# Two attention layers over 32 graphs: the order in which each stage's waits are written

**Profile.** The page is one execution under the profiler, slowest core; times in us unless marked ns, Lnnn a source line. Parts: engine busy times, 40 slices in busy tenths (PEclk is TensorE's granted clock), DMA queues, the critical chain, the costliest instruction groups (busy, mean ns, idle before and its releaser), DMA issues.

```text
span 1521.5 us, 43109 instructions
## 1 busy us (share of the span) xinstructions
PE 1442.9 (95%) x13312; PEld 1199.4 (79%) x13312; DVE 1299.4 (85%) x4358; ACT 1197.5 (79%) x3913; POOL 1283.5 (84%) x1674
## 2 busy tenths in 40 slices
PE   5999999999999999999999999999999999999995
PEld 5778787887887887888888878878888878878884
DVE  5888888889888888888888888888888888888883
ACT  5887787887787877888878878877887878878883
POOL 4888888888888888888888888888888888988984
PEclk9999999999999999999999999999999999999997
DMA  5645546546545555556456455465465465564453
GB/s 180 150 98 132 136 121 143 138 119 143 141 124 142 130 129 140 128 132 147 120 141 140 120 138 142 114 145 139 118 146 137 117 141 138 129 151 120 109 134 108
DMA packets 116389, 202.34 MB, mean 133 GB/s; under 512 B 30656, under 2 KB 83392, under 8 KB 116160
## 3 DMA queue, kind: packets, MB, share of 16 engines
q1 hardware_dynamic: 99840, 179.92, 48.8%
q10 hardware_dynamic: 16320, 19.66, 4.3%
HBM read 51.64 MB, written 13.63 MB: 43 GB/s over the span
## 4 chain that ended last, share of the span: by engine, by line
PE 47%; DVE 15%; SPq 12%; issue 8%; POOL 6%; ACT 6%; DMA 5%; DVEq 0%; POOLq 0%; ACTq 0%
PE misc_bank L704 22%; SPq L231 11%; PE values_bank L663 7%; DVE neg L532 7%; PE score_bank L641 6%; PE misc_bank L735 5%; DMA moved<-blocks 4%; PE misc_bank L684 3%; PE probT_bank L653 3%; DVE stats L495 3%; ACT prob L412 2%; POOL headsT_low L334 2%; ACT normed L429 2%; POOL inv_dev L302 2%; DVE blocks L545 2%
## 5 line engine op out<-in xcount | busy, mean ns | idle before, releaser
L412 ACT ACTIVATE prob<-neg,guard 128x256 f32<-128x256 f32 x1536 | 761.0, 498 | 87.6 <-PE probT_bank L653 50.2
L532 DVE CUSTOM_DVE_ANT_0 neg<-score_bank,bias 128x256 f32<-128x256 f32 x1536 | 557.9, 416 | 46.5 <-PE score_bank L641 44.1
L317 POOL TENSOR_TENSOR half<-neg 128x256 f32<-128x256 f32 x768 | 551.4, 740 | 37.7 <-DVE guard L532 26.7
L545 DVE STREAM_TRANSPOSE blocks<-prob 128x1024 f32<-128x1024 f32 x256 | 318.4, 1244 | 80.9 <-ACT prob L412 59.9
L412 ACT ACTIVATION_READ_ACCUMULATOR prob<-neg,guard 128x1 f32 x1536 | 290.5, 189 | 0.0
L324 POOL TENSOR_TENSOR half<-half 128x512 f32<-128x512 f32 x192 | 247.7, 1290 | 18.7 <-POOL half L317 0.4
L334 POOL TENSOR_TENSOR headsT_low<-headsT,headsT_high 128x512 fp32r<-128x512 f32 (+1 forms) x128 | 129.0, 1008 | 116.6 <-ACT headsT_high L452 116.6
L641 PE MATMUL score_bank<-qk 32*128 32x256 f32 x3072 | 220.0, 400 | 5.4 <-DVE guard L532 5.4
L641 PEld LDWEIGHTS score_bank<-qk 32*128 32x128 f32 x3072 | 138.8, 184 | 45.1 <-issue 32.5
L653 PE MATMUL probT_bank<-identity,prob 128*128 128x128 f32 x1024 | 158.0, 277 | 2.1 <-ACT probT L423 1.2
L423 ACT ACTIVATE probT<-probT_bank 128x512 f32<-128x512 f32 x256 | 148.2, 579 | 11.7 <-PE probT_bank L653 11.5
(11 more groups left out here) (89 smaller groups left out, 3625.3 us busy)
## 6 DMA issues: line engine op xcount, KB each, us to landing
moved<-blocks SPq DMA_DIRECT2D x1024, 128.0 KB, 2.5
sharesT<-share_dram SPq DMA_DIRECT2D x256, 96.0 KB, 2.5
out<-rows SPq DMA_DIRECT2D x32, 384.0 KB, 3.0
rows<-x ACTq DMA_DIRECT2D x30, 384.0 KB, 3.1
bias<-adj ACTq DMA_DIRECT2D x30, 256.0 KB, 3.8
share_dram<-share_rows SPq DMA_DIRECT2D x64, 16.0 KB
rows<-x SPq DMA_DIRECT2D x2, 384.0 KB, 6.1
neg<-w0q SPq DMA_DIRECT2D x1, 576.0 KB, 5.6
```

The lines of the kernel that those rows point to most:

```text
L317: nc.gpsimd.tensor_tensor(half[:, step % GROUP, :, :], n[:, :, 0:N // 2], n[:, :, N // 2:N], ALU.add).then_inc(half_done, 1)
L412: nc.scalar.activation(prob[:, (u.k * HEADS + step) % PROB, q, :], neg[:, step % NEG, q, :], ACT.Exp, scale=-1.0, bias=guard[u.k % 2][:, s ...
L532: nc.vector.tensor_tensor_reduce(out=neg[:, step % NEG, q, :], in0=score_bank[step % GROUP][:, q * N:(q + 1) * N], in1=bias[u.t % GRAPHS][ ...
L545: nc.vector.transpose(blocks[:, :, pair * n:(pair + 1) * n].rearrange("p a (b i) -> p b a i", i=HEAD), prob[:, at:at + PAIR, :, :].rearran ...
```

**Timings so far.**

| what | before |
|---|---|
| time, median of 3 runs | 1526.56 us |
| the profiled execution's own time | 1523.32 us |
| its span | 1521.5 us |
| granted TensorE clock, mean | 0.99 |
| TensorE matmul busy | 1442.9 us (95%) |
| VectorE busy | 1299.4 us (85%) |
| GpSimd busy | 1283.5 us (84%) |
| ScalarE busy | 1197.5 us (79%) |
| chain that ended last | PE 47%, DVE 15%, SPq 12%, issue 8%, POOL 6%, ACT 6%, DMA 5% |

**Computes.**

```python
def layer(x, bias, Wq, Wk, Wv, bv, Wo, bo):        # 32 graphs, 256 nodes, hidden 384, 12 heads of 32
    h = jnp.maximum(_layernorm(x, axis=-1), 0.0)
    q = (h @ Wq.T).reshape(B, N, NUM_HEADS, HEAD)
    k = (h @ Wk.T).reshape(B, N, NUM_HEADS, HEAD)
    v = (h @ Wv.T + bv).reshape(B, N, NUM_HEADS, HEAD)
    a = jnp.einsum('bnhd,bmhd->bhnm', q, k) * SCALE + bias[:, None, :, :]
    pad_mask = jnp.all(a == 0, axis=-1)
    a = jnp.where(pad_mask[..., None], -jnp.inf, a)
    a = jnp.nan_to_num(jax.nn.softmax(a, axis=-1))
    o = jnp.einsum('bhnm,bmhd->bnhd', a, v).reshape(B, N, HIDDEN)
    return x + o @ Wo.T + bo
x = layer(x, adj + adj, *weights_of_layer_0)       # layer 0
x = layer(x, adj, *weights_of_layer_1)             # layer 1
```

**Modification.** In the stages with more than one wait, the order of the `wait_ge` calls changes; the same semaphores are waited for with the same counts, and the instructions, their order on each engine and the buffers are as before. On TensorE the wait for a free PSUM bank (`use_bank`), which stood ahead of each stage that needs a bank, now stands inside the stage behind its first wait. Beside the stages shown, `move_blocks`, `spread_share`, `invert_deviation`, `add_half`, `add_rest`, `copy_probT`, `rows_high`, `copy_qk`, `add_value_bias`, `turn_share`, `scale_heads`, `scores` and `transposes` have their lines swapped in the same way.

```diff
             def heads_low(u, part):
                 groups = part_groups(part)
+                pool.wait_ge(heads_high_done, u.count(PARTS, part + 1))
                 pool.wait_ge(out_ready, u.before(1).count(TILES, TILES))
-                pool.wait_ge(heads_high_done, u.count(PARTS, part + 1))
...
             def exps(u, step):
 
+                act.wait_ge(neg_done, u.count(2 * HEADS, 2 * step + 1))
                 before = u if step >= PROB else u.before(1)
                 of = (step - PROB) % HEADS
                 if of < MOVED:
...
                 for q in range(TILES):
-                    act.wait_ge(neg_done, u.count(2 * HEADS, 2 * step + q + 1))
+                    if q > 0:
+                        act.wait_ge(neg_done, u.count(2 * HEADS, 2 * step + q + 1))
...
             def normalise(u, i):
+                act.wait_ge(shift_done, u.count(1, 1))
                 act.wait_ge(rowsT_ready, u.count(TILES, 0))
-                act.wait_ge(shift_done, u.count(1, 1))
...
             def heads_high(u, part):
                 groups = part_groups(part)
+                act.wait_ge(heads_done, u.count(PARTS, part + 1))
                 act.wait_ge(out_ready, u.before(1).count(TILES, TILES))
-                act.wait_ge(heads_done, u.count(PARTS, part + 1))
...
             def mean(u, i):
 
+                dve.wait_ge(stats_done, u.count(TILES, i + 1))
                 dve.wait_ge(shift_done, u.count(1, 0))
-                dve.wait_ge(stats_done, u.count(TILES, i + 1))
...
+                if step % GROUP == 0:
+                    dve.wait_ge(scores_done, u.count(GROUPS, step // GROUP + 1))
+                dve.wait_ge(exp_done, u.count(2 * HEADS, 2 * (step + 1 - NEG)))
+                dve.wait_ge(half_done, u.count(HEADS, step + 1 - NEG))
                 if step == 0:
                     dve.wait_ge(bias_loaded[u.t % GRAPHS], 16 * (u.t // GRAPHS + 1))
-
-                dve.wait_ge(exp_done, u.count(2 * HEADS, 2 * (step + 1 - NEG)))
-                dve.wait_ge(half_done, u.count(HEADS, step + 1 - NEG))
-                if step % GROUP == 0:
-                    dve.wait_ge(scores_done, u.count(GROUPS, step // GROUP + 1))
...
             def result(u, i):
+                dve.wait_ge(out_ready, u.count(TILES, i + 1))
                 dve.wait_ge(residual_done, u.count(1, 1))
-                dve.wait_ge(out_ready, u.count(TILES, i + 1))
...
             def transpose_rows(u, i):
                 pe.wait_ge(normed_done, u.count(TILES, i + 1))
+                use_bank(transpose_rows, u, i)
...
+                if which == 0:
+                    use_bank(project_queries, u, c)
...
             def project_v(u, i):
+                use_bank(project_v, u, i)
...
             def project_out(u, i):
                 pe.wait_ge(heads_split_done, u.count(PARTS, PARTS))
+                use_bank(project_out, u, i)
...
                     if u is not None:
-                        if stage in uses:
-                            use_bank(stage, u, i)
                         stage(u, i)
```

More of the change, by code:

```diff
@@ L227, in move_blocks @@
                     sync.wait_ge(vo_low_done, 2)
+                sync.wait_ge(blocks_done, u.count(MOVED // PAIR, MOVED // PAIR))
                 sync.wait_ge(heads_ready, u.before(1).count(PARTS, 1))
-                sync.wait_ge(blocks_done, u.count(MOVED // PAIR, MOVED // PAIR))
                 for of in range(QUADS):
@@ L238, in spread_share @@
             def spread_share(u, _):
+                sync.wait_ge(share_written, u.count(16, 16))
                 sync.wait_ge(heads_done, u.before(1).count(PARTS, PARTS))
-                sync.wait_ge(share_written, u.count(16, 16))
                 for a in range(QUADS):
@@ L296, in invert_deviation @@
             def invert_deviation(u, _=0):
+                pool.wait_ge(mean_done, u.count(TILES, TILES))
                 pool.wait_ge(normed_done, u.count(TILES, 0))
-                pool.wait_ge(mean_done, u.count(TILES, TILES))
                 nc.gpsimd.tensor_scalar(var_eps[:, :], mean_var[:, :, 1], EPS, None, ALU.add).then_inc(eps_done, 1)
@@ L310, in add_half @@
             def add_half(u, step):
+                pool.wait_ge(neg_done, u.count(2 * HEADS, 2 * step + 2))
                 if step % GROUP == 0:
                     pool.wait_ge(eighth_done, u.count(GROUPS, step // GROUP))
-                pool.wait_ge(neg_done, u.count(2 * HEADS, 2 * step + 2))
                 n = neg[:, step % NEG, :, :]
@@ L321, in add_rest @@
                 heads = slice(GROUP * g, GROUP * (g + 1))
+                pool.wait_ge(half_done, u.count(HEADS, GROUP * (g + 1)))
                 pool.wait_ge(guard_done, u.before(2).count(2, 2))
-                pool.wait_ge(half_done, u.count(HEADS, GROUP * (g + 1)))
                 nc.gpsimd.tensor_tensor(half[:, :, :, 0:N // 4], half[:, :, :, 0:N // 4], half[:, :, :, N // 4:N // 2],
@@ L420, in copy_probT @@
                     act.wait_ge(vo_low_done, 2)
+                act.wait_ge(probT_ready, u.count(TURNED, n + 1))
                 act.wait_ge(heads_ready, u.before(1).count(PARTS, PARTS))
-                act.wait_ge(probT_ready, u.count(TURNED, n + 1))
                 nc.scalar.activation(probT[:, n, :, :].rearrange("p a b -> p (a b)"),
@@ L432, in rows_high @@
             def rows_high(u, i):
+                act.wait_ge(rowsT_ready, u.count(TILES, i + 1))
                 act.wait_ge(v_ready, u.before(1).count(TILES, 0))
                 act.wait_ge(qk_ready, u.before(1).count(CH, 0))
-                act.wait_ge(rowsT_ready, u.count(TILES, i + 1))
                 nc.scalar.activation(rowsT_high[u.k % 2][:, :, i * P:(i + 1) * P],
@@ L441, in copy_qk @@
             def copy_qk(u, c):
+                act.wait_ge(qk_ready, u.count(CH, c + 1))
                 act.wait_ge(scores_done, u.before(1).count(GROUPS, 0))
-                act.wait_ge(qk_ready, u.count(CH, c + 1))
                 nc.scalar.activation(qk[u.k % 2][:, :, c * N:(c + 1) * N],
@@ L512, in add_value_bias @@
             def add_value_bias(u, i):
+                dve.wait_ge(v_ready, u.count(TILES, i + 1))
                 dve.wait_ge(heads_ready, u.before(2).count(PARTS, 2))
-                dve.wait_ge(v_ready, u.count(TILES, i + 1))
                 nc.vector.tensor_tensor(values[u.k % 2][:, i, :], misc_bank[MISC["v"][i]][:, 0:H], v_bias[u.layer][:, :],
@@ L562, in turn_share @@
             def turn_share(u, _):
+                dve.wait_ge(share_done, u.count(1, 1))
                 dve.wait_ge(share_written, u.count(16, 0))
-                dve.wait_ge(share_done, u.count(1, 1))
                 nc.vector.transpose(share_rows[:, :], share[:, :]).then_inc(share_rows_done, 1)
@@ L568, in scale_heads @@
                 groups = part_groups(part)
+                dve.wait_ge(heads_ready, u.count(PARTS, part + 1))
+                dve.wait_ge(share_spread, u.count(16 * QUADS, 16 * QUADS))
                 dve.wait_ge(heads_split_done, u.before(1).count(PARTS, PARTS))
-                dve.wait_ge(share_spread, u.count(16 * QUADS, 16 * QUADS))
-                dve.wait_ge(heads_ready, u.count(PARTS, part + 1))
                 width = (2 - part) * N
@@ L633, in scores @@
             def scores(u, g):
+                pe.wait_ge(neg_done, u.count(2 * HEADS, 2 * GROUP * g))
                 pe.wait_ge(qk_done, u.count(CH, g + 1))
-                pe.wait_ge(neg_done, u.count(2 * HEADS, 2 * GROUP * g))
                 t = qk[u.k % 2]
@@ L647, in transposes @@
                 n = step - MOVED
+                pe.wait_ge(exp_done, u.count(2 * HEADS, 2 * (step + 1)))
                 pe.wait_ge(act_copy_done, u.count(TURNED, n))
-                pe.wait_ge(exp_done, u.count(2 * HEADS, 2 * (step + 1)))
                 for k in range(TILES):
@@ L742, in _, with use_bank @@
             last_use = [None, None]
-            def use_bank(stage, u, i, wait=True):
+            def use_bank(stage, u, i):
                 bank = MISC[uses[stage][0]][i]
-                if wait and last_use[bank] is not None:
+                if last_use[bank] is not None:
                     before, v, n = last_use[bank]
```

**After the run.** The kernel needs nearly the same time, 0.35% less.

The changed kernel takes 1521.19 us (median of 7 runs, 1518.62 to 1522.83); in the same sessions the kernel before takes 1525.15 us (7 runs, 1524.9 to 1528.92). The ratio of the means (1520.79 to 1526.17 us) is 0.9965, with a 95% interval of 0.9952 to 0.9978: faster by 0.35%, about 5 us; the medians lie 4 us apart.

A forecast was written before the change was run, and what follows sets the result against it. One loop per unit crossing all engines was taken to set the time; hand-over gains of 0.27 us a unit, 17 us over 64 units, counted at two thirds, 11 us, gave 1515.5 us, in 8 of 10 cases 1504 to 1526.

The forecast's parts named there:

- the wait written first rides on the compute instruction: At each engine's hand-over: later-written waits are separate events ahead of the instruction; writing the late wait first shortens the hand-over.
- The gain of the loop: On the loop per unit crossing all engines: shorter hand-overs, unchanged work, 0.27 us a unit, 17 us over 64 units.
- Scores to VectorE: Hand-over from TensorE's scores to VectorE's negate_scores: falls from 0.16 to about 0.08 us.
- normalised rows to TensorE: Hand-over from the normalised rows to TensorE's row transposes: falls from 0.14 to about 0.07 us.
- The other four: Hand-overs at mean, heads_high, heads_low and normalise: 0.03 us gained at each, estimated from the 0.02 us event.
- the second row transposes: On TensorE, their bank wait (60 waits) comes last but is now second; result, which feeds it, gains about as much.
- two thirds of it would arrive: Whole kernel: block moves end last in some stretches and PE is 95% busy, so 11 of 17 us count.
- the exponentials' wait would cost nothing: On ScalarE, exponentials' wait on the transposes (62 waits) comes last but is now second; it lies where ScalarE has slack.
- The way to a slower kernel: Both late waits on the setting path, 0.14 us a unit, gains lost: 9 us, 1535 us; slower by over 0.2%: 0.11.

**Why the prediction was right in direction and range, and too large in size.**

The forecast was 1515.5 us, 11 us faster, with 1504 to 1526 as its range; the time is 1521.19 us, and by the ratio the gain is 5 us. The main cause of the outcome: the change takes 0.36 us out of the loop through all engines (22.79 to 22.43 us a unit in undisturbed units), and a second loop, through SyncE's 16 block moves, takes about 23 us and more in most units and hardly gets shorter (23.35 and 23.22 us on average in the units that are longer than the undisturbed ones). With only 12 of the 16 moves of a unit issued, in both kernels, the same change takes the time from 1509.72 to 1486.17 us, 23.5 us; with all of them 5 us.

**That the wait written first rides on the compute instruction, and the others stand ahead of it as events: right.** Where VectorE's wait for the scores was written last, an event came between the scores and VectorE, and the hand-over took 0.16 us; written first, there is none, and it took 0.02 us. The counter-example has the same sign: the exponentials' wait on the transposes went from first to second, became an event (line 407, 256 times and 17 ns each; none before), and its hand-over went from 0.04 to 0.10 us. Which wait stays on the instruction stands in the traces' operands. Before, all 128 ACTIVATE of heads_high carry the semaphore of out_ready, the wait written first, and the 128 events of line 451 that of heads_done; in the changed kernel, with the two swapped, all 128 ACTIVATE carry that of heads_done, and the 128 events (line 452) that of out_ready. The semaphore of the scores is in the 192 events of line 530 before, and on 191 compute instructions of VectorE (line 532) and in one event in the changed kernel; in that one case, the first unit's, another wait stands ahead of it.

**The gain of the loop, estimated at 0.27 us a unit, 17 us in all: right in kind, and too small.** The hand-overs gave 0.50 us, of which 0.36 us stayed on the loop. Scores to VectorE gave 0.14 us where 0.08 had been counted, normalised rows to TensorE 0.09 where 0.07 had been. The other four (mean, heads_high, heads_low, normalise), counted at 0.03 us each from the length of the event, gave 0.07, 0.06, 0.06 and 0.06: what went with such an event was more than its own length of 0.02 us.

**That the second row transposes, whose wait for a free bank is now written second, are fed by a step (result, on VectorE) that gains about as much: wrong.** The branch from GpSimd's shift over the guards to result stayed at 4.37 us (4.36 after), so the 0.15 us gained on the other branch, by normalise and the first row transposes, were nearly all lost again at the second ones, which now wait: 0.13 us later against the scores ahead of them. That is about the difference between 0.50 and 0.36. A part of it may be the wait's new place (from result to these transposes it is 0.12 us before and 0.15 us after); with that wait first in this one stage nothing was run.

**That two thirds of it would arrive: this is the step that failed.** The prediction named the block moves and discounted a third for them; of 23 us about a fifth arrived. The chain of before gave the moves' issues 11% only, but that is the share of a chain that took whichever loop ended last, and half of the units (28 of 57) were already longer than the undisturbed pass; in 26 of 53, TensorE's weighing of the moved blocks already started right at the landing of the last. The two loops were nearly equal: 22.79 us on the one, and 23.35 us on average in the units that were not at it. After the change 42 of 57 units are longer, 40 of 53 weighings start at the landing (none where only 12 moves are issued), and VectorE's and TensorE's waits for the moves went from 26.7 to 71.6 us together.

**That the exponentials' wait would cost nothing, as ScalarE has slack: doubtful.** ScalarE is idle for a fifth of the span (79% busy in both kernels), but in the loop through the moves this exponential comes right behind the transposes. Putting its waits back gave about 4 us, twice (ratios 0.9935 and 0.9938, where the changed kernel has 0.9965), with intervals that overlap: likely, not shown. The loop through the moves itself grew by 0.07 us at this place (9.56 to 9.63 us from the weighing to the last turned block) and fell back to 9.56 us with these waits put back. It is not the main cause, because a kernel with the old order there and the new order only on the loop through all engines was no faster than the changed one (0.9977, 0.9959 to 0.9996).

**The way to a slower kernel did not come.** It put the two waits that are now written second on the setting path, at 0.14 us a unit together, and let the gains vanish in the block moves. Both did cost something, 0.06 us at the exponentials and 0.13 us at the second row transposes, but on two different loops, and the gains of 0.50 us on the second of them were larger.

**What to carry to other kernels.**

The order in which the waits are written was worth time here where it took an event out of the loop that set the time (23.5 us with 12 moves a unit), and little where a second loop set it in most units (5 us with 16): look which wait a hand-over's event carries, and write the one that really comes last first, per stage and per role, not by the name of the stage (the exponentials wait for the scores in one step and for the transposes in another). Where the loop forks and joins again, look at both branches: at the second row transposes here, 0.13 of the 0.15 us gained on one branch were lost again, as the other branch kept its length (4.37 and 4.36 us). Before pricing such a gain, list the length of every unit: here half of them were longer than the shortest regular one, a second loop was about as long as the first, and a shorter first loop bought little. By these numbers the next thing to shorten is the second loop, where SyncE took 10.0 us at the least to issue the 16 moves of one unit; that was only tried by leaving 4 of them out.

**What the runs showed of the hardware that was not expected.**

- A wait that stood as a separate event cost more than the event's own length: on VectorE the event took 0.05 us and the hand-over with it 0.16 us, without it 0.02 us. On TensorE the hand-over was 0.14 and 0.05 us (the event 0.05 us), on ScalarE 0.10 and 0.04 us (0.02), on GpSimd 0.14 and 0.08 us (0.02).
- Issuing one block move held SyncE for 0.52 to 0.60 us in 94% of the 1024 cases before, and in 93% in the changed kernel. For the 16 of a unit, from the first start to the last end, it is 10.0 us at the least and 10.2 us by the median before, 10.5 us in the changed kernel. Taking 4 of 16 away took 19 us off the kernel before by itself (1509.72 beside 1529.08 us, 0.9875 of its time), though the issues were only 11% of its chain.
